# Unread TensorE products in front of the later pairs' projections, means, variances and gate logits

## The diff under test

Unread products are also issued in front of the projection (`project_out`), mean and variance of pairs 1 to 3, and in front of the gate logit of every pair. Each `(signal, value, count)` waits for an earlier event of the same step and then issues `count` products. Before the variance of pair 0, three products behind `hc_ready` become two.

```diff
             def mean(step, place):
                 _, p, ln = step
-                if (p, ln) == (0, 1):
-                    meanwhile(place[:, 0, 0:N], (h2_ready, 1, 2))
+                if ln:
+                    meanwhile(place[:, 0, 0:N], (h2_ready, at(p, 2, 1), 2))
                 pe.wait_ge(hs_ready[ln], p + 1)
...
             def var(step, place):
                 _, p, ln = step
-                if (p, ln) == (0, 1):
-                    meanwhile(place[:, 0, 0:N], (hc_ready[1], 1, 3), (sq_ready[1], 1, 2))
+                if ln:
+                    meanwhile(place[:, 0, 0:N], (hc_ready[1], p + 1, 2), (sq_ready[1], p + 1, 2))
                 pe.wait_ge(sqs_ready[ln], p + 1)
...
             def project_out(step, place):
                 _, b, _ = step
+                if b > 0:
+                    meanwhile(place[:, 0, 0:N], (att_ready, at(b, 4, 4), 2), (ah_ready, at(b, 4, 4), 2))
                 pe.wait_ge(al_ready, at(b, 4, 4))
...
             def gate_logit(step, place):
                 _, b, _ = step
+                meanwhile(place[:, 0, 0:N], (zp_ready, at(b, 2, 1), 2))
                 pe.wait_ge(zp_ready, at(b, 2, 2))
```

## The program it belongs to

```python
def _layernorm(x, axis=-1, eps=1e-05):
    m = jnp.mean(x, axis=axis, keepdims=True)
    v = jnp.var(x, axis=axis, keepdims=True)
    return (x - m) / jnp.sqrt(v + eps)
...
    h = _L0_tok_ref(x, L0_tok_W, L0_tok_b)          # 16x16 patches -> 256 features, + pos
    h = jnp.concatenate([cls rows, h], axis=1)      # 197 rows per image
    h = h + _L0_attn_ref(_layernorm(h), ...)        # 16 heads: qkv, stablemax3(q k / 4), v, w_out
    h = h + _L0_ffn_ref(_layernorm(h), ...)
...
    # in _L0_ffn_ref
        u = jax.nn.sigmoid(jnp.einsum('bsd,do->bso', x, Wu) + bu)[..., 0]
        k = jnp.clip(jnp.ceil(u * n_exp), 1, n_exp).astype(jnp.int32)
        h = jax.nn.relu(jnp.einsum('bsd,edf->bsef', x, W1) + b1)
        y = jnp.einsum('bsef,efd->bsed', h, W2) + b2
        for i in range(1, n_exp + 1):
            e_idx = (s_idx + i - 1) % n_exp
            out = out + where(k >= i, u / i, 0.0) * (y of expert e_idx)
```

## Baseline

| | value |
|---|---|
| time, median of 3 runs | 553.1 us |
| profiled execution, its time / span of its slowest core | 551.48 us / 549.6 us |
| TensorE (PE) busy | 502.1 us, 91% |
| VectorE (DVE) busy | 348.7 us, 63% |
| ScalarE (ACT) / GpSimd (POOL) busy | 294.7 us / 276.8 us |
| share of TensorE in the chain that ended last | 75% |
| existing unread products (L1037) | x29, 135.0 to 148.9 us |
| idle of TensorE with a named cause, 290 to 550 us | 0.8 + 0.6 + 0.5 + 0.4 us |
| longest holes of TensorE, 250 to 276 us | 1.40, 0.94, 0.46, 0.46 us |

### Profiler output for the unedited kernel

The page is one execution under the profiler, slowest core; times in us unless marked ns, Lnnn a source line. Parts: engine busy times, 40 slices in busy tenths (PEclk is TensorE's granted clock), DMA queues, the critical chain, the costliest instruction groups (busy, mean ns, idle before and its releaser), DMA issues.

```text
span 549.6 us, 8877 instructions; the slowest of 8 cores (546.1 to 549.6 us)
## 1 busy us (share of the span) xinstructions
PE 502.1 (91%) x3013; PEld 418.7 (76%) x3013; DVE 348.7 (63%) x575; ACT 294.7 (54%) x423; POOL 276.8 (50%) x269
## 2 busy tenths in 40 slices
PE   5798969795889999999799999999999999999995
PEld 2376556553678798887588898978889899999995
DVE  2348565752788767657997756488876854773212
ACT  0334277960237478833367769433688855322241
POOL 2137999960043345998233634342455545556652
PEclk9886656676788899999969999999999999999999
DMA  7865778899034454896455558983676665887761
GB/s 166 240 214 185 226 227 239 235 264 290 0 118 150 119 174 123 178 223 192 145 139 172 177 173 164 185 269 104 197 233 178 180 211 174 224 269 241 243 193 31
DMA packets 64011, 102.56 MB, mean 187 GB/s; under 512 B 22112, under 2 KB 24800, under 8 KB 63968
## 3 DMA queue, kind: packets, MB, share of 16 engines
q1 hardware_dynamic: 54416, 76.56, 50.1%
q0 software_dynamic: 6720, 25.17, 15.1%
q10 hardware_dynamic: 2832, 0.28, 0.4%
HBM read 76.00 MB, written 18.48 MB: 172 GB/s over the span
## 4 chain that ended last, share of the span: by engine, by line
PE 75%; DVE 13%; issue 5%; ACT 3%; POOL 1%; DMA 1%; SPq 0%; DVEq 0%; ACTq 0%; POOLq 0%
PE ps L1028 19%; PE ps L1029 17%; PE ps L1030 17%; PE ps L1060 6%; PE ps L1126 5%; PE ps L1164 5%; DVE lows L830 4%; DVE probs L842 2%; PE ps L1078 2%; PE ps L1053 1%; DMA x<-in_xT 1%; PE ps L1071 1%; ACT probs L663 1%; DVE ez L896 1%; POOL h L560 1%
## 5 line engine op out<-in xcount | busy, mean ns | idle before, releaser
L555 POOL TENSOR_TENSOR hid_l<-hid,hid_h 128x396 fp32r<-128x396 f32 x128 | 140.7, 1103 | 207.1 <-DVE hid_h L922 169.4
L707 ACT ACTIVATE hid<-ps,b1s 128x396 f32<-128x396 f32 x128 | 75.8, 592 | 134.0 <-PE ps L1030 133.7
L1028 PE MATMUL ps<-xn_h,wf 128*128 128x396 f32 x256 | 96.1, 375 | 1.4 <-issue 1.4
L1028 PE MATMUL ps<-hid_h,wf 128*128 128x396 f32 x256 | 94.0, 367 | 0.6 <-POOL hid_l L555 0.6
L1029 PE MATMUL ps<-xn_l,wf 128*128 128x396 f32 x256 | 89.4, 349 | 0.0
L1030 PE MATMUL ps<-xn_h,wf 128*128 128x396 f32 x256 | 89.3, 349 | 0.0
L1029 PE MATMUL ps<-hid_l,wf 128*128 128x396 f32 x256 | 88.6, 346 | 0.0
L1030 PE MATMUL ps<-hid_h,wf 128*128 128x396 f32 x256 | 88.5, 346 | 0.0
L842 DVE SCALAR_TENSOR_TENSOR probs<-probs,ps 99x792 f32<-99x792 f32 x64 | 61.3, 975 | 24.2 <-ACT probs L663 23.9
L830 DVE TENSOR_REDUCE lows<-ps 99x4 f32<-99x788 f32 x64 | 59.8, 969 | 13.0 <-PE ps L1126 13.0
L922 DVE CAST hid_h<-hid 128x396 fp32r<-128x396 f32 x96 | 40.0, 422 | 42.5 <-ACT hid L707 42.3
(11 more groups left out here) (119 smaller groups left out, 783.2 us busy)
## 6 DMA issues: line engine op xcount, KB each, us to landing
wf<-w_halves SPq DMA_DIRECT2D x232, 256.0 KB, 3.5
w_halves<-wf POOLq DMA_DIRECT2D x12, 1024.0 KB, 6.4
stage<-in_w POOLq DMA_DIRECT2D x16, 512.0 KB, 9.2
w_halves<-wf POOLq DMA_DIRECT2D x8, 512.0 KB, 5.7
x_odd<-in_xT SPq DMA_DIRECT2D x2, 1188.0 KB, 9.3
q_st<-qc_h SPq DMA_DIRECT2D x12, 198.0 KB, 7.3
k_st<-ka_h SPq DMA_DIRECT2D x12, 198.0 KB, 8.9
out_rows<-rows SPq DMA_DIRECT2D x28, 52.0 KB, 2.0
```

The source lines that it names most:

```text
L555: nc.gpsimd.tensor_tensor(hid_l[:, c % H_RING], hid[:, c % H_RING], hid_h[:, c % H_RING].bitcast(F32), ALU.subtract).then_inc(hidl_ready, 1)
L707: nc.scalar.activation(hid[:, c % H_RING], ps[:, U0 + c % 2, 0:N], ACT.Relu, bias=b1s[:, expert_of(c), c % FB:c % FB + 1]).then_inc(hid_re ...
L1028: mm(place, wh, mh, start=start, stop=False)
```

## Forecast, written ahead of the run

TensorE was taken to bound the kernel from about 290 us on, VectorE between 250 and 280 us. Added products of 4.3 and 0.8 us summed to about +5.1 us, less some 1 us for the clock: 557.3 us, range 553.5 to 560.0.

## Timing with the edit

The edit cost 0.77% of the run time.

The changed kernel takes 558.27 us (median of 21 runs) against 553.1 us (median of 21 runs of the kernel before). The ratio is 1.0077, with a 95% interval of 1.0056 to 1.0099: 4.3 us more (3.1 to 5.5). That is slower, by less than 1%. The medians are over all runs, the ratio and the 4.3 us over the fast ones alone, in which no die is slowed down, so they are less than the 5.2 us between the medians.

What follows compares the result with a forecast made beforehand.

Steps and rivals of the forecast that it cites:

- Price of a product: In TensorE's queue, each added product costs 0.18 us from start to start, like one of the same shape in an unbroken row.
- 24 products at full price, 4.3 us: In pairs 2 and 3, where TensorE practically never waits, 24 added products at 0.18 us each cost 4.3 us.
- Pair 1's products mostly vanish: Of 2.3 us for the 13 products outside pairs 2 and 3, two thirds disappear in VectorE-bound holes, leaving 0.8 us.
- The clock gives about 1 us back, with one chance in four: Before the drop at 270 to 280 us, products may keep slow cores' clock up: some 1 us gained on average.
- The bound of 3.5 us: Most that keeping the clock up on slow cores can bring, from spans of 549.6 (core 7) and 546.1 us (core 6).
- The sum: Whole kernel: about +5.1 us of products against some 1 us from the clock, likeliest 557.3 us.
- The way to the other side: Products around 245 to 271 us hold all cores' clock, early waits swallow half of pairs 2 and 3's products: 551.5 us.

## Afterwards

### Why the prediction was right, and where a term was off

**The main cause is TensorE's own time.** The kernel became 4.3 us slower (558.27 against 553.1 us, ratio 1.0077, 1.0056 to 1.0099), because 24 of the 37 added products stand in the stretches of pairs 2 and 3, where TensorE has work without a break. From one real product at about 303 us (the variance of pair 3's first layernorm) to the end, the kernel before takes 245.4 to 245.8 us on its eight cores, the changed one 248.7 to 249.0 us: +3.3 us. With only those 24 products in the kernel the same stretch takes 248.8 to 249.1 us, and with the new waits but no product 245.4 to 246.2 us. With twice the products in these two pairs it takes 253.5 to 254.0 us and the kernel 561.93 us. So it is the products' time and not the waits. (The 4.9 us of the second 24 products hold 1.0 us of other waits that grew and 0.4 us that vanished in a hole, so the price per product is better read from the rows below.)

**Price of a product: right.** The prediction took 0.18 us from start to start, the step of neighbouring products of the same shape. In the changed kernel four of them push the projection of pair 3 back by 0.72 us, and two push the mean back by 0.36 us. The Trainium skill, "TensorE: Matmul & The Clock Gate", section "Wait — 56ns, not 53.3ns?", states N / 2.4 GHz plus about 2.5 ns for back-to-back products at the full clock, which for N = 396 would be an estimate of 0.168 us; this trace shows 0.18 us, and the measurement decides.

**24 products at full price, 4.3 us: 1.0 us too much.** The step that was off is that TensorE "practically never waits" in pairs 2 and 3, so that every product is paid for. It measured 3.3 us. The products in front of the gate logits found a hole right behind them in both pairs. In pair 2 it stands before the transposition that follows the gate logit. The timeline of core 0 of the kernel before, the weight load of this transposition:

```profile
387.24 0.20 PEld L1152 LDWEIGHTS ps<-ident,lows 99*128 99x128 f32 x2 [0.75 <-DVE probs L842]
```

and on core 1 of the changed kernel

```profile
391.41 0.23 PEld L1152 LDWEIGHTS ps<-ident,lows 99*128 99x128 f32 x2 [0.39 <-DVE probs L842]
```

The transposition waits for VectorE (the profile names `probs`), whether TensorE comes early or late, and the idle time shrinks by two products, 0.36 us. All eight cores show 0.74 or 0.75 us before and 0.38 or 0.39 us after. In pair 3 the timeline of TensorE on core 0 of the kernel before has a hole before an expert product:

```profile
488.35 0.42 PE L1028 MATMUL ps<-hid_h,wf 128*128 128x396 f32 x1 [0.63 <-POOL hid_l L555]
```

On core 1 of the changed kernel it measures 0.27 us, again 0.36 us less. That explains 0.7 us of the 1.0 us that did not arrive. Another 0.1 us goes in front of the first products behind the two means (0.07 us each), and 0.1 us behind TensorE's last product, which comes 3.4 us later while the span ends 3.3 us later; the rest was not assigned. Pair 3's hole was among the idle times with a named cause that were read before the change (0.6 us). Pair 2's was not, since it stands at a weight load and not at a product.

**Pair 1's products mostly vanish: right.** The prediction let two thirds of the 13 products outside pairs 2 and 3 disappear in holes, and kept 0.8 us. In pair 1, the four in front of the projection cost nothing. The stretch that ends there takes 60.6 to 61.1 us with and without them on cores at the same clock, since without them the projection had waited 0.90 us for VectorE's `at_l`. It still waits a little: the row of four takes 0.72 us, and the projection starts 0.98 us behind its first product (core 1 of the changed kernel):

```profile
244.39 0.88 PE L1037 MATMUL ps<-wa_h 128*128 128x396 f32 x4
245.37 0.45 PE L1028 MATMUL ps<-at_h,wa_h 128*128 128x396 f32 x1
```

The next eight are 1.4 us of products and add 1.2 us up to the gate logit (27.3 us on average over 24 cores without them, 28.5 us over 24 with them). Of that, 0.5 us is given back before the 303 us mark (33.0 against 32.5 us), most of it in the hole behind the gate logit, which shrinks by two products, 0.36 us (core 7 of the kernel before, core 0 of the changed one):

```profile
272.51 0.43 PE L1126 MATMUL ps<-q_st,k_st 50*99 50x198 f32 x4 [0.94 <-DVE lows L830]
...
273.11 0.43 PE L1126 MATMUL ps<-q_st,k_st 50*99 50x198 f32 x4 [0.58 <-DVE lows L830]
```

The balance is +0.7 us of 2.2 us, so two thirds did disappear. With pair 1's products alone the kernel took 554.1 us, ratio 1.0015 (0.9973 to 1.0058), which does not tell it from the kernel before. The change around pair 0 was not run alone, so its part is only what is left of the sum: 4.3 - 3.3 - 0.7 = 0.3 us, well inside the uncertainty.

**The clock gives about 1 us back, with one chance in four: it gave nothing.** The prediction saw core 7 fall to 0.76 where core 6 kept 1.00 and gave the products a chance to prevent this. In the window of 262 to 304 us they changed the form of the dip and not its size. Of 24 cores in three kernels without products in pair 1 (the kernel before, the new waits alone, pairs 2 and 3 alone), 12 fall, all to a mean of 0.88, and 12 keep 1.00. Of 24 cores in three kernels with them (the changed kernel, pair 1 alone, pairs 2 and 3 doubled), 22 fall, 15 of them only to 0.96 or 0.92. The mean granted clock is 0.940 without and 0.934 with them, and what the dips cost between pair 1's projection and the 303 us mark, against cores that keep the full clock, is 0.7 us without and 0.6 us with them.

The bound of 3.5 us was itself too wide. It was the difference of the spans of cores 7 and 6, but core 7 was already 2.8 us behind at the variance of pair 2's first layernorm (182.8 against 180.1 us), and the dip cost it only 1.2 us (33.5 against 32.3 us from pair 1's gate logit to the 303 us mark). Over all cores a dip costs 1.4 us on average, so no dips at all would have given 1.4 us on a core that falls and 0.7 us on an average one.

A likely reason is the idle time that stays. Two holes in this window are no wait that the change touches: 1.39 or 1.40 us in front of the first expert product of pair 1, on every core of all six kernels, and 1.93 to 2.11 us at a block of scores that waits for VectorE's `lows`, about eleven microseconds later, on every core that has the full clock there. Cores that keep the clock have them too, so they are not enough by themselves, and that they start the dips was not tried.

**The sum** came out close: 557.3 us against a median of 558.27 us, and +4.2 us against the +4.3 us of the ratio. Two errors cancelled, and that is luck: 1.0 us too much for the products of the late pairs, and about 1 us too much for what the clock gives back. The way to the other side, holes that swallow half of the late products and a clock held on all cores, came true only for a quarter of the products and not for the clock.

### What to carry to other kernels

Products that nobody reads are free only while the engine would have waited anyway; count the ones that fall in stretches where it is full, at the start-to-start step of neighbouring products, and that is the loss. Look for the holes that can swallow them at weight loads too, and behind the inserted work, not only in front of the step that it precedes. Before filling a stretch to hold the clock, find the hole ahead of the fall, and compare several cores: a fall that half of the cores show in one run and not in the next is no gain that the slowest core can count on.

### What was not expected of the hardware

The dips of the granted clock took two forms, by whether pair 1 had the added products. Without them a core had none or fell to a mean of 0.88 over 42 us (nine in one fall of some ten microseconds, three in two shorter ones); with them most cores had less (0.96 or 0.92), and only 2 of 24 had none. The difference lies at the second of the two holes, the wait for `lows` of 1.9 us. Of the 12 cores without the products that still had the full clock there, none fell behind it. Of the 11 such cores with the products, nine fell, 0.5 to 1.7 us after the hole had ended, though the hole is as long. Core 0 of the changed kernel shows the hole, and the clock in its windows:

```profile
281.38 0.43 PE L1126 MATMUL ps<-q_st,k_st 50*99 50x198 f32 x4 [1.94 <-DVE lows L830]
...
core 0: us, PE busy (x) PEld busy (x) DVE busy (x) ACT busy (x) POOL busy (x), PEclk, DMA share, GB/s
281.00:282.50 1.50, 1.12 (x8) 1.01 (x9) 1.50 (x4) 1.50 (x3) 0.76 (x1) 1.00 1.01 378
282.50:286.00 3.50, 3.50 (x15) 2.86 (x13) 3.47 (x6) 1.19 (x2) 2.26 (x2) 0.51 0.31 100
...
262.00:304.00 42.00, 36.32 (x233) 29.70 (x233) 38.60 (x65) 25.27 (x34) 14.82 (x12) 0.96 0.51 150
```

Why the same hole is followed by a fall in one kernel and not in the other stays open. These nine falls cost little: from pair 1's gate logit to the 303 us mark the nine cores take 32.3 to 32.4 us, the two with the products and no fall 32.0 us, and those without the products and without a fall 32.3 us.

And added work can open a hole as well as fill it: doubling the products of pairs 2 and 3 took one wait of TensorE for GpSimd from 0.27 to 0.78 us, behind an operation of VectorE that took 1.17 us instead of 0.35 us when it started just behind one of GpSimd.
